# A four-layer graph network: part of the last layer's gathers moved into the stage before it

### What does this kernel compute?

```python
h = relu(layernorm(x)); x = x + L0(h, weight[edge_type], src, dst)   # sum over edges of one of 32 products
h = relu(layernorm(x)); x = x + L1(h, src, dst, W, gamma, beta)      # mean, elu, batch norm over all nodes
h = relu(layernorm(x)); x = x + L2(h, src, dst, ...)                 # attention over the edges of a node
h = relu(layernorm(x)); x = x + L3(h, edge_attr, src, dst, ...)
# L3, with m = h @ W
e = concat([ew * m[dst], ew * m[src], ew * ea]) @ Wpre + bpre        # per edge
agg = concat([mean, min, max, std])                                  # of e, per destination
out = concat([m, agg, scaled agg, ...]) @ Wpost + bpost
r = sigmoid(ir + hr); z = sigmoid(iz + hz); n = tanh(i_n + r * h_n)  # a GRU cell, of out and h
return (1 - z) * n + z * h
```

### What was edited?

- Setup: GpSimd gathers the own rows of groups 1, 3, ..., 15 for layer 0 into `XD`; layer 0 leaves those eight groups' gathers out.
- All-nodes stage: the Newton steps on GpSimd are gone; ScalarE computes the reciprocal root by Ln and Exp with a table load before and one behind them in each unit. Loads and stores of 125 partitions are each split into 112 and 13. GpSimd issues the 80 indirect DMAs for ten groups of the last layer (1, 3, ..., 15, 0, 2), two in each unit.
- Last layer: these ten groups are read from `XD`; the copy of target indices is moved from GpSimd to ScalarE with its wait; TensorE turns the previous group's result back behind the sums' products, and VectorE scans the next sums behind the scaling.

```diff
+        EARLY = 16
+        def early_rows(pool, groups):
+            for i in groups:
+                for c in range(8):
+                    nc.gpsimd.indirect_dma_start(XD[:, i * 512 + c * D:i * 512 + (c + 1) * D], None, x,
+                                                 bass.IndirectOffsetOnAxis(ap=LI[:, i, 1, c:c + 1], axis=0)).then_inc(sem("own rows landed"), 16)
+            pool.wait_ge(sem("own rows landed"), 128 * len(groups))
...
+                early_rows(pool, range(1, EARLY, 2))
...
                 def body(i, r, k):
-                    gather_targets(i, k)
+                    if not early(i, k):
+                        gather_targets(i, k)
...
+        PARTS = (slice(0, 112), slice(112, DP))
+        AHEAD = (1, 3, 5, 7, 9, 11, 13, 15, 0, 2)
...
                 def load(i, k):
-                    sp.dma_start(G[k][0:DP].rearrange("p c d -> p (c d)"), x_u[:, bass.ds(i, 1), :].rearrange("p a c -> p (a c)")).then_inc(sem(f"d landed {k}"), 16)
+                    for q in PARTS:
+                        sp.dma_start(G[k][q].rearrange("p c d -> p (c d)"), x_u[q, bass.ds(i, 1), :].rearrange("p a c -> p (a c)")).then_inc(sem(f"d landed {k}"), 16)
...
-                    sp.dma_start(out_u[:, bass.ds(i, 1), :].rearrange("p a c -> p (a c)"), OD[k].rearrange("p c d -> p (c d)")).then_inc(sem(f"d written {k}"), 16)
+                    for q in PARTS:
+                        sp.dma_start(out_u[q, bass.ds(i, 1), :].rearrange("p a c -> p (a c)"), OD[k][q].rearrange("p c d -> p (c d)")).then_inc(sem(f"d written {k}"), 16)
...
-                def newton(i, k):
...
+                def ahead(q):
+                    slot, c = q // 8, q % 8
+                    t, i = rows(XD[:, slot * 512:(slot + 1) * 512]), AHEAD[slot]
+                    nc.gpsimd.indirect_dma_start(t[:, c, :], None, tb, bass.IndirectOffsetOnAxis(ap=IX[:, i * 8 + c:i * 8 + c + 1], axis=0)).then_inc(sem("ahead landed"), 16)
-                def body(i, n, j):
-                    if unit_exists(i + 4):
-                        newton(i + 4, j % 2)
-                    combine(i, j % 2)
+                for i in range(UNITS):
+                    combine(i, i % 2)
                     if unit_exists(i + 6):
-                        biased(i + 6, n + 3, (j + 6) % CYCLE)
-                units(pool, body)
+                        biased(i + 6, i // 2 + 3, (i + 6) % CYCLE)
+                    for q in range(2 * i, 2 * i + 2):
+                        if q < 8 * len(AHEAD):
+                            ahead(q)
...
                     nc.scalar.activation(ND[k], PS[7][:, 0:DW], ACT.Tanh, bias=col(C_DIN)).then_inc(sem("d n"), 1)
+                    if unit_exists(i + 4):
+                        load_log_exp(act)
+                        ln_rstd(act, k, "d", i + 4)
+                        nc.scalar.preload_act_table_set("sigmoid_and_others")
                     if unit_exists(i + 2):
                         ht(i + 2, (j + 2) % 4)
...
-                def write_rows(i, n, k):
-                    if not (isinstance(i, int) and i < 2):
-                        pool.wait_ge(sem(f"l3 written {k}"), 128 * n)
-                        pool.sem_inc(sem("l3 out turn"), 1)
-                    nc.gpsimd.tensor_copy(SCT[:, k, :], LI[:, bass.ds(i, 1), 2, :].rearrange("p a c -> p (a c)")).then_inc(sem("l3 dst staged"), 1)
+                def write_rows(i, k):
                     pool.wait_ge(sem("l3 dst staged"), i + 1)
...
-                for i in range(5):
-                    gather_rows(i, i % 2)
+                gather_rows(4, 0)
                 def body(i, r, k):
-                    if exists(i + 5):
+                    if exists(i + 5) and not is_ahead(i + 5, 1 - k):
                         gather_rows(i + 5, 1 - k)
...
+                def targets(i, n, k):
+                    if not (isinstance(i, int) and i < 2):
+                        act.wait_ge(sem(f"l3 written {k}"), 128 * n)
+                    nc.scalar.activation(SCT[:, k, :], LI[:, bass.ds(i, 1), 2, :].rearrange("p a c -> p (a c)"), ACT.Copy).then_inc(sem("l3 dst staged"), 1)
...
-                    if began(i - 1):
-                        back(i - 1)
                     for h, c in enumerate(both):
                         pe.wait_ge(sem("l3 scaled"), 2 * i + h + 1)
                         ins = nc.tensor.matmul(PS[3][:], bd[("sumA", "sumB")[h]][:], ZZ[:, c], start=False, stop=(h == 1))
                     ins.then_inc(sem("l3 total"), 1)
+                    if began(i - 1):
+                        back(i - 1)
...
                 def body(i, r, k):
-                    if exists(i + 1):
-                        sums(i + 1)
                     dve.wait_ge(sem("l3 scalers landed"), 32 * i + 32)
...
+                    if exists(i + 1):
+                        sums(i + 1)
```

More of the change, by code:

```diff
@@ L913, in scan_pair, with early, landings @@
                 dve.wait_ge(sem(name), n + 2 * h + 2)
+        def early(i, k):
+            return k == 1 and (not isinstance(i, int) or i < EARLY)
+        def landings(i, r, k):
+            return 128 * ((i - EARLY) // 2) + 128 if k else 128 * r + 128
         with nc.Block() as block:
@@ L941, in body @@
                         ln_rstd(act, k, "l0", i + 2)
-                        act.wait_ge(sem(f"l0 dst landed {k}"), 128 * r + 128)
+                        if not early(i, k):
+                            act.wait_ge(sem(f"l0 dst landed {k}"), landings(i, r, k))
                         targets(i + 2, k)
-                rounds(act, body)
+                rounds(act, body, tail=6)
             @block.gpsimd
@@ L966, in body @@
                 def body(i, r, k):
-                    gather_targets(i, k)
+                    if not early(i, k):
+                        gather_targets(i, k)
                     if exists(i + 3):
                         gather_sources(i + 3, 1 - k)
-                rounds(pool, body, first=2, peel=2)
+                rounds(pool, body, first=2, peel=2, tail=6)
             @block.sync
@@ L1073, in add @@
                     dve.wait_ge(sem("l0 sums back"), i + 1)
-                    dve.wait_ge(sem(f"l0 dst landed {k}"), 128 * n + 128)
-                    nc.vector.tensor_tensor(rows(XD[:, bass.ds(i * 512, 512)]), rows(PS[7][:]), XG[k][:], ALU.add).then_inc(sem("l0 x1"), 1)
+                    xd = rows(XD[:, bass.ds(i * 512, 512)])
+                    own = xd
+                    if not early(i, k):
+                        dve.wait_ge(sem(f"l0 dst landed {k}"), landings(i, n, k))
+                        own = XG[k][:]
+                    nc.vector.tensor_tensor(xd, rows(PS[7][:]), own, ALU.add).then_inc(sem("l0 x1"), 1)
                 nc.vector.memset(CR[:], 0.0).then_inc(sem("l0 carry clear"), 1)
@@ L1103, in body @@
                         ln_out(dve, k, "l0", i + 2, twice=True)
-                rounds(dve, body, first=2, peel=2)
+                rounds(dve, body, first=2, peel=2, tail=6)
                 scan(NPAIR - 1, (NPAIR - 1) // 2, (NPAIR - 1) % 2)
@@ L1928, in gnn_kernel @@
         RHD = RH[:, 0:DW]
-        NEWTON = [big[5][:, k * 64:(k + 1) * 64].rearrange("p (n c) -> p n c", c=8) for k in range(2)]
-        GUESS = float(0x5f3759df)
         with nc.Block() as block:
@@ L1969, in _ @@
                 for k in range(2):
-                    sp.wait_ge(sem(f"d written {k}"), 16 * (UNITS // 2))
+                    sp.wait_ge(sem(f"d written {k}"), 32 * (UNITS // 2))
             @block.gpsimd
@@ L1974, in biased @@
                 def biased(i, n, j):
-                    pool.wait_ge(sem(f"d landed {j % 2}"), 16 * n + 16)
+                    pool.wait_ge(sem(f"d landed {j % 2}"), 32 * n + 32)
                     if not (isinstance(i, int) and i < 8):
@@ L2010, in combine @@
                     nc.gpsimd.tensor_tensor(FD1[k], ND[k], FD0[k], ALU.add).then_inc(sem("d f"), 1)
-                for i in range(3):
-                    biased(i, i // 2, i)
[L2013 to L2019, removed]
-                def body(i, n, j):
-                    if unit_exists(i + 4):
-                        newton(i + 4, j % 2)
-                    combine(i, j % 2)
-                    if unit_exists(i + 6):
-                        biased(i + 6, n + 3, (j + 6) % CYCLE)
-                units(pool, body)
+                def ahead(q):
+                    slot, c = q // 8, q % 8
+                    t, i = rows(XD[:, slot * 512:(slot + 1) * 512]), AHEAD[slot]
+                    nc.gpsimd.indirect_dma_start(t[:, c, :], None, tb, bass.IndirectOffsetOnAxis(ap=IX[:, i * 8 + c:i * 8 + c + 1], axis=0)).then_inc(sem("ahead landed"), 16)
+                for i in range(6):
+                    biased(i, i // 2, i)
+                for i in range(UNITS):
+                    combine(i, i % 2)
+                    if unit_exists(i + 6):
+                        biased(i + 6, i // 2 + 3, (i + 6) % CYCLE)
+                    for q in range(2 * i, 2 * i + 2):
+                        if q < 8 * len(AHEAD):
```

(80 more changed lines are left out.)

### What did one profiled run look like?

One profiled execution on the slowest core, in us unless ns is written; L12 is line 12 of the kernel. 1 busy time (PEld: TensorE's weight loads), 2 busy tenths in 40 slices (PEclk: granted clock), 3 DMA queues, 4 the chain that ended last, 5 costly groups with the idle time before them and its releaser, 6 DMA issues. The chain is left out here.

```text
span 2898.1 us, 28580 instructions
## 1 busy us (share of the span) xinstructions
PE 1942.7 (67%) x5928; PEld 955.6 (33%) x5928; DVE 1915.6 (66%) x3542; ACT 913.6 (32%) x1515; POOL 1773.1 (61%) x2188
## 2 busy tenths in 40 slices
PE   2469999995666644355551263777776689888885
PEld 2334444443444422112211131333333233333332
DVE  6857776766888846645557677665565577777763
ACT  0000000000211234435540064333333465565553
POOL 1077777774555546577742134777775777777774
PEclk9879999997777767767775587899888699999997
DMA  2034343442212123211113332122222444444441
GB/s 64 3 103 128 114 133 113 127 124 55 47 46 52 36 74 119 85 25 25 25 20 118 125 120 68 47 58 61 59 57 67 115 122 127 132 129 127 127 131 37
DMA packets 151893, 242.24 MB, mean 84 GB/s; under 512 B 42617, under 2 KB 70500, under 8 KB 150981
## 3 DMA queue, kind: packets, MB, share of 16 engines
q1 hardware_dynamic: 109470, 203.57, 23.1%
q0 software_dynamic: 38400, 37.35, 6.6%
q10 hardware_dynamic: 3958, 0.63, 0.1%
HBM read 183.38 MB, written 66.71 MB: 86 GB/s over the span
## 5 line engine op out<-in xcount | busy, mean ns | idle before, releaser
L1127 POOL DMA_INDIRECT G<-ta,ST x400 | 391.2, 978 | 222.7 <-issue 114.7
L1016 PE MATMUL ps<-big,W0S 128*128 128x512 f32 x800 | 355.4, 598 | 7.5 <-DVE big L1056 7.5
L2205 POOL DMA_INDIRECT XD<-tb,ST x200 | 245.1, 1226 | 76.8 <-issue 59.4
L954 POOL DMA_INDIRECT G<-in_x_dram,ST x200 | 191.5, 958 | 157.8 <-ACT ST L921 98.7
L2216 POOL DMA_INDIRECT out_dram<-XG,SCT x200 | 225.8, 1129 | 97.8 <-issue 53.3
L881 ACT ACTIVATE SQ<-XC 128x512 f32<-128x512 f32 x150 | 94.5, 630 | 542.3 <-DVE XC L876 424.8
L962 POOL DMA_INDIRECT XG<-in_x_dram,ST x200 | 192.5, 962 | 62.8 <-issue 62.5
L1016 PEld LDWEIGHTS ps<-big,W0S 128*128 128x128 f32 x800 | 149.8, 192 | 178.5 <-issue 170.6
L1132 PE MATMUL ps<-ident,H 128*128 128x128 f32 x300 | 60.8, 338 | 204.6 <-DVE H L897 204.6
L1431 POOL TENSOR_TENSOR H<-G,big 128x512 f32<-128x512 f32 x50 | 68.9, 1377 | 151.1 <-ACT G L1503 143.9
L1591 DVE TENSOR_TENSOR_SCAN big<-big,CR,H 64x512 f32<-64x512 bf16 x100 | 151.4, 1514 | 7.2 <-DVE H L1581 1.5
(11 more groups left out here) (449 smaller groups left out, 4898.5 us busy)
## 6 DMA issues: line engine op xcount, KB each, us to landing
ta<-XD SPq DMA_DIRECT2D x50, 256.0 KB, 2.1
Y<-XD SPq DMA_DIRECT2D x50, 256.0 KB, 2.4
W0S<-ew_d SPq DMA_DIRECT2D x25, 512.0 KB
TY<-rcnt_d SPq DMA_DIRECT2D x25, 512.0 KB
ta<-in_x_dram SPq DMA_DIRECT2D x25, 500.0 KB
tb<-in_x_dram SPq DMA_DIRECT2D x25, 500.0 KB
G<-in_x_dram SPq DMA_DIRECT2D x50, 250.0 KB
out_dram<-XG SPq DMA_DIRECT2D x50, 250.0 KB
```

The costliest lines, as they stand in the source:

```text
L954: nc.gpsimd.indirect_dma_start(G[k][:, c, :], None, x, bass.IndirectOffsetOnAxis(ap=ST[k][:, 0, c:c + 1], axis=0)).then_inc(sem(f"l0 src l ...
L1016: ins = nc.tensor.matmul(PS[2 + 2 * h + m][:], W0S[:, g, 2 * m:2 * m + 2, :].rearrange("p l o -> p (l o)"), MASKED[h][g], start=(g == 0), ...
L1127: nc.gpsimd.indirect_dma_start(G[k][:, c, :], None, table, bass.IndirectOffsetOnAxis(ap=ST[k][:, 0, c:c + 1], axis=0)).then_inc(sem(f"{nam ...
L2205: nc.gpsimd.indirect_dma_start(G3[k][:, c, :], None, tb, bass.IndirectOffsetOnAxis(ap=ST[k][:, 0, c:c + 1], axis=0)).then_inc(sem(f"l3 lan ...
```

### How fast was the old version?

| | before |
|---|---|
| median of three runs | 2900.98 us |
| the profiled execution | 2899.79 us, span 2898.1 us |
| busy: TensorE | 1942.7 us (67%) |
| busy: VectorE | 1915.6 us (66%) |
| busy: GpSimd | 1773.1 us (61%) |
| busy: ScalarE | 913.6 us (32%) |
| granted TensorE clock, mean | 0.839 |

### What was expected?

GpSimd was taken to bound the last layer and TensorE the first layer, with VectorE waiting for a store in the all-nodes stage. From 2901 us, minus 75 (last layer), minus 30 (all-nodes) and zero (first layer) gave 2796, range 2745 to 2845.

### Faster or slower?

Faster: a run takes 5.0% less time than it did.

The changed kernel takes 2755.94 us (median of four runs, 2754.16 to 2758.42) beside 2900.59 us for the kernel before: a ratio of 0.9502, 95% interval 0.9485 to 0.9518, or about 145 us less. The profiled executions have spans of 2898.1 and 2756.5 us.

| stage, us | before | after | difference |
|---|---|---|---|
| setup | 101.0 | 107.4 | +6.4 |
| layer 0 | 528.1 | 499.2 | -28.9 |
| layers 1 and 2 | 1110.1 | 1112.6 | +2.5 |
| all-nodes stage | 457.0 | 379.1 | -77.9 |
| last layer | 660.3 | 615.9 | -44.4 |

A forecast was written before the change was run, and what follows sets the result against it.

The forecast's parts named there:

- the term of the last layer: Last layer: minus 75 us, with GpSimd setting the pace and ten of 25 groups' gathers taken out.
- strongest way to a slower kernel: All-nodes stage: two table loads with Ln and Exp add 150 us in full, kernel 2976 us; chance of slower 0.04.
- the term of zero: First layer: TensorE is busy 94% of the time, so fewer gathers give almost nothing; counted as zero.
- the pace: Last layer: a group falls from 23.9 us to 21.9, TensorE next at 20.7; 25 times 2.0 is 50 us.
- the start: Last layer: groups 0 to 3 are at hand where five gathers of 12.8 us stood first; 25 us.

### Why was the prediction right in sum, and wrong in its terms?

The forecast was 2796 us (2745 to 2845), from 75 us less in the last layer, 30 less in the all-nodes stage and nothing in layer 0. The kernel took 2755.94 us, inside the range, but the terms were 44, 78 and 29 (with 6 us lost in the setup). One term was too large, two too small; the direction was right, the sizes were not. That the sum came within 40 us is luck in part: the term of the last layer was 31 us too large, the other two were 48 and 29 us too small.

**Main cause: the all-nodes stage, 457.0 to 379.1 us, because GpSimd no longer computes the reciprocal root.** The prediction took VectorE's 3.3 us wait for a store as what the stage could win, named the Newton steps (the reciprocal root by small GpSimd operations) only among what would shorten it, and estimated 8.1 us a unit of 1000 nodes instead of 8.7. What it left out is GpSimd's own sequence in the kernel before, 1850 to 2100 us (line, engine, operation, count; busy, mean ns; idle before and what ended it):

```profile
L2010 POOL TENSOR_TENSOR XD<-XD 128x500 f32<-128x500 f32 x29 | 35.9, 1238 | 1.5
L1979 POOL TENSOR_TENSOR XD<-G,CB 128x512 f32<-128x512 f32 x28 | 35.5, 1269 | 0.0
L1995 POOL TENSOR_TENSOR big<-big 128x8 f32<-128x8 f32 x87 | 28.5, 327 | 6.8
L2000 POOL TENSOR_TENSOR big<-big 128x8 f32<-128x8 f32 x58 | 26.3, 453 | 4.8
L1998 POOL TENSOR_SCALAR big<-big 128x8 f32<-128x8 f32 x87 | 22.9, 263 | 17.1 <-POOL big L1995 17.1
L1993 POOL TENSOR_TENSOR big<-big 128x8 f32<-128x8 f32 x87 | 17.3, 199 | 6.9
L1986 POOL TENSOR_SCALAR big<-SM 128x8 f32<-128x8 f32 x29 | 13.2, 454 | 15.9 <-DVE SM L885 15.5
L2000 POOL TENSOR_TENSOR SM<-big 128x8 f32<-128x8 f32 x29 | 5.8, 201 | 2.4
L1990 POOL TENSOR_SCALAR big<-big 128x8 int32<-128x8 int32 x29 | 5.7, 196 | 5.5 <-POOL big L1986 5.5
```

Busy 191.1 us and idle 60.9 us: 252 us for a window of 250 (operations that reach over its edges count whole), and only 15.5 us of the idle time are a wait for another engine. The rest are gaps in GpSimd's own sequence, which a busy share of 76% counts as slack. GpSimd was full at 8.68 us a unit, 5.6 us of it for a root of 128 by 8 numbers. With the whole change but the split, so with the chain gone and the transfers in one piece, the stage took 398.8 us, 58 us less; with only the split put into the kernel before, 445.4 us, 12 us less, while VectorE's wait for the store fell from 3.4 to 0.7 us a unit; with all of it 78 us less. So the store that VectorE waited for was the visible wait, and the Newton chain the larger cause. Two things that came with the chain's removal were not run by themselves: GpSimd's loop over the units was unrolled, and the granted TensorE clock, which stood at a mean of 0.89 between its two levels (1.2 and 2.4 GHz) before and at 0.90 with the split alone, rose to 1.00 in the changed kernel, where the two matmuls behind a tanh took 620 ns each on average instead of 840.

**The split is real but second.** Transfers of 125 partitions moved at 125 GB/s with the DMA engines 32% busy (before, 1958.5 to 1960.5 us); in two pieces a stretch of the changed kernel, 1908 to 1909.5 us, ran at 258 GB/s, gathers included, with these engines 72% busy for the loads and stores alone:

```profile
q1 hardware_dynamic: 127, 0.25, 32.2%
```

```profile
q1 hardware_dynamic: 205, 0.35, 71.8%
```

(Packets, MB, share of 16 engines.) The Trainium skill, page "DMA: Bandwidth & Descriptors", section "Why a DMA increments its semaphore by 16 and not by 1", says that such a transfer uses the largest number of engines up to 16 that divides the outermost sizes of both its sides, which makes 5 for 125, 16 for 112 and 13 for 13. The traces agree: 5 of 16 would be 31%, and they show 32.2% before the split.

**The price on ScalarE was as feared, and only moved the limit.** The prediction's strongest way to a slower kernel was that two table loads with Ln and Exp would come in full on the chain from one unit's tanh to the next, about 3 us a unit or 150 us. They are on that chain. ScalarE in one unit of the changed kernel (start us, duration, operation, and the wait before it):

```profile
1900.53 0.68 ACT L2059 ACTIVATE XD<-ps,cols 128x500 f32<-128x500 f32 x1 [1.04 <-PE ps L2096]
1901.22 1.28 ACT L72 ACT_TABLE_LOAD   x1
1902.52 0.30 ACT L899 ACTIVATE SM<-SM,cols 128x8 f32<-128x8 f32 x1
1902.85 0.21 ACT L901 ACTIVATE SM<-SM 128x8 f32<-128x8 f32 x1
1903.08 1.28 ACT L2063 ACT_TABLE_LOAD   x1
1904.37 0.59 ACT L2029 ACTIVATE big<-ps 128x500 f32<-128x500 f32 x1
1904.85 0.67 ACT L2033 ACTIVATE big<-ps,cols 128x500 f32<-128x500 f32 x1
...
1907.58 0.68 ACT L2059 ACTIVATE XD<-ps,cols 128x500 f32<-128x500 f32 x1 [0.97 <-PE ps L2096]
```

From tanh (L2059) to tanh it is 7.05 us: tanh, load, Ln, Exp, load, copy and r gate fill 5.0 us, then VectorE's reset and TensorE's finish follow. The changed kernel without the two loads took 5.94 us a unit, 48 us less in all. The loads therefore cost about 1.1 us of each unit, but they replaced a limit of 8.68 us by one of 7.05 us.

**Layer 0: the term of zero was wrong by 29 us.** The step was "TensorE is busy 94% of the time, so fewer gathers give almost nothing". The missing 6% were a wait that leads back to GpSimd's gathers. The waits of TensorE and VectorE in the kernel before, 300 to 500 us (engine, tile and line; what it waited for: us in total, times, longest):

```profile
PE ps L1008 <- DVE H L897: 12.5, 9, 1.4
DVE SM L874 <- DMA G<-in_x_dram,ST: 50.8, 10, 5.4
```

TensorE's 12.5 us of idle time in these 200 us are all waits for VectorE's rows, and VectorE waits for the gathers. The groups of GpSimd, 330 to 600 us:

```profile
L954 POOL DMA_INDIRECT G<-in_x_dram,ST x112 | 105.7, 944 | 34.1 <-issue 32.9 <-ACT ST L921 1.2
L962 POOL DMA_INDIRECT XG<-in_x_dram,ST x104 | 99.4, 956 | 31.7 <-issue 31.7
```

Busy and gaps sum to 270.9 us for a window of 270; 1.2 us is a wait. Each indirect DMA is 0.95 us and a gap of 0.30, so 16 of them make 20.1 us, the measured distance between finished groups from the fourth on. TensorE alone needs 18.5 us: that was the distance of the first four groups, while the lead of the first gathers lasted, and it is that of the first twenty after the change. The Trainium skill, page "Perfetto Trace Analysis", section "Identifying the Most-Contended Engine", goes by occupancy (busy share) for VectorE, ScalarE and GpSimd, calls it for these a fair measure of how close a kernel is to the roofline (the engine's limit) too, and does not accept matmul busy time as such a measure for TensorE. The trace agrees in the order: of the three engines GpSimd was the busiest (151.54 of 200 us) and set the pace, and TensorE at 94% did not. It does not agree in how close: at 76% GpSimd had nothing left. With only the early rows put into the kernel before, layer 0 took 500.9 us instead of 528.1, and the setup 6.4 us more, since the 200 pairs of comparisons on VectorE, 74.8 us from the first to the last start before, took 81.3 us beside the gathers. All in all that kernel took 2881.16 us, 20 us less.

**Last layer: right mechanism, wrong next limit.** The prediction said that GpSimd sets the pace, took ten of 25 groups' gathers off it (128 us), let a group fall from 23.9 us to 21.9 (TensorE's 20.7 plus 1.2), and counted 50 us for the pace and 25 for the start. GpSimd did bound the layer in the kernel before (2238 to 2898 us):

```profile
L2205 POOL DMA_INDIRECT XD<-tb,ST x200 | 245.1, 1226 | 76.8 <-issue 59.4 <-ACT ST L1121 17.4
L2216 POOL DMA_INDIRECT out_dram<-XG,SCT x200 | 225.8, 1129 | 97.8 <-issue 53.3 <-DVE XG L2479 24.8 <-POOL SCT L2211 19.7
L2211 POOL COPY SCT<-LI 128x8 int32 (+1 forms) x25 | 10.3, 413 | 0.1
```

These rows sum to 655.9 of 660.3 us, of which 42.2 us are waits for ScalarE and VectorE. The start gave 17 us (first tanh 71.8 us after the stage's beginning before, 54.6 after), the pace 25 (561.6 us from the first tanh to the last before, 536.3 after) and the end 2. The step that was mis-sized is the pace: an interval fell from 23.4 us to 22.3 on average, not from 23.9 to 21.9. Before, the first 13 intervals ran at 23.5 us, faster than GpSimd's own 24.5 us a group (655.9 less 42.2 us, over 25 groups), on the lead of five groups gathered in advance; the next seven took 24.5 to 25.2. Afterwards the next limit is not TensorE but a ring through VectorE and ScalarE, a chain of operations that leads from one group back to the same operation of the next. Its longest pieces in the changed kernel, from the chain of waits, 2299 to 2323 us (start, duration, what):

```profile
2299.23 1.14 DVE XD L2479
2300.40 1.06 ACT big L2320
2301.48 1.28 DVE big L2485
...
2305.67 1.28 ACT L2357
2306.96 0.70 ACT big L2359
...
2309.93 1.28 ACT L72
```

```profile
2317.45 2.34 DVE big L2467
2319.79 2.24 DVE XD L2475
2322.03 0.04 DVE CR L2477
2322.07 1.14 DVE XD L2479
```

From the mean (L2479) of one group to that of the next it is 22.84 us: square, variance, Ln, Exp, table load, gates, table load, then weighting, scaling and the two scans. No GpSimd piece stands in it. With the two swaps in the order of TensorE's and VectorE's work undone, the changed kernel took 23.4 to 23.6 us a group and 2772.51 us in all. The swaps alone on the kernel before gave 10 us of the last layer, and there through GpSimd, whose DMAs were busy 460.5 us instead of 470.9 with the same waits; the gathers ahead with the index copy moved gave 28, both gave 44. So of the 128 us of gathers taken off GpSimd, with the index copies, 28 us came back with the swaps undone and 34 beside them (44 less 10); most of the rest is idle time of GpSimd: 46.4 us ahead of its second set of gathers, and 10.5 us ahead of the writes of every other group. The cost of the 80 gathers inside the all-nodes stage was not isolated by a run.

### What carries over to other kernels?

To find the engine that sets the pace, add to its busy time the gaps that it spends on its own sequence (regular gaps marked "issue" and waits for its own last result), and see whether the sum fills the stretch; an engine can be full at a busy share of 76%. A single long gap marked "issue" is no such gap: GpSimd's 10.50 us in the changed last layer were idle time (a wait that the profile does not name), where 0.30 us was its regular gap. A long wait in another engine's row may only mirror the full engine, as the wait for the store did: shortened alone it gave 12 us, and with the chain gone and the transfers left as they were the stage took 58 us less. Before counting what a freed engine gives, follow the ring of operations from one group's result to the next one's through all engines; the busiest engine's total alone does not give it.

### What did the runs show of the hardware that was not expected?

- A GpSimd operation on 128 by 8 numbers took 196 to 454 ns on average in the kernel before, so 14 of them for one root cost 5.6 us with their gaps; one of those at 454 ns took 196 with the split alone. Ln and Exp on the same data took 0.30 and 0.21 us on ScalarE, and even two table loads of 1283 ns did not use up that difference.
- In the kernel before with the split alone, VectorE's relu and scaling of 128x512 took 1414 ns on average where the same operation took 715 ns before (1850 to 2100 us in both), and GpSimd's addition of 128x512 took 1564 ns where it took 1269 ns. One of the two engines' operations then seems to stand until the other's is done: in 19 of 29 units GpSimd's addition of 128x500 had begun 0.01 us earlier and took 1235 to 1245 ns, and VectorE's operation took 1771 to 1783; in the other ten VectorE began 0.05 to 0.10 us earlier and took 691 to 694 ns, and the addition took 1687 to 1739. So part of what a shorter wait gives can be lost again.
- The two swaps, which touch no GpSimd instruction, made GpSimd's indirect DMAs in the last layer of the kernel before shorter: 1200 and 1102 ns on average for gathers and writes, where it was 1226 and 1129. That makes up the swaps' whole gain there; no run shows the reason.
